# Shared-key attention on one core: value products of two key blocks issued together

**Trace summary.** One profiled execution on the slowest core, in us unless ns is written; L12 is line 12 of the kernel. 1 busy time (PEld: TensorE's weight loads), 2 busy tenths in 40 slices (PEclk: granted clock), 3 DMA queues, 4 the chain that ended last, 5 costly groups with the idle time before them and its releaser, 6 DMA issues.

```text
span 1795.5 us, 25372 instructions
## 1 busy us (share of the span) xinstructions
PE 1652.9 (92%) x9788; PEld 985.1 (55%) x9788; DVE 1042.1 (58%) x1863; ACT 766.0 (43%) x1757; POOL 408.7 (23%) x456
## 2 busy tenths in 40 slices
PE   7999879999999999699997888986999999979998
PEld 4666544433333335445564455764777777764556
DVE  4666577787787772343444863325777787942222
ACT  3421235666767776222111121115677767731110
POOL 2321000001100000220000037703555555630000
PEclk9998879999999999889998999988999999999999
DMA  5000220000000002010000030000000020000000
GB/s 173 2 7 15 57 72 2 1 2 1 1 2 1 1 1 99 1 49 0 1 0 15 1 117 1 1 0 6 7 1 7 1 80 1 1 1 0 12 12 24
DMA packets 28360, 34.95 MB, mean 19 GB/s; under 512 B 5713, under 2 KB 24722, under 8 KB 27730
## 3 DMA queue, kind: packets, MB, share of 16 engines
q1 hardware_dynamic: 28242, 33.35, 5.9%
HBM read 23.74 MB, written 2.10 MB: 14 GB/s over the span
## 4 chain that ended last, share of the span: by engine, by line
PE 80%; DVE 11%; POOL 3%; ACT 3%; issue 3%; DMA 0%; SPq 0%; POOLq 0%; DVEq 0%; ACTq 0%
PE PS L1155 8%; PE PS L1142 7%; PE PS L1114 6%; PE PS L1396 6%; PE PS L1402 6%; PE PS L2234 6%; PE PS L1417 5%; DVE arena L1320 3%; PE PS L2223 3%; PE PS L2201 3%; PE PS L1898 2%; PE PS L1881 2%; PE PS L339 2%; PE PS L2177 2%; PE PS L1191 2%
## 5 line engine op out<-in xcount | busy, mean ns | idle before, releaser
L1244 ACT ACTIVATE arena<-PS 128x512 f32<-128x512 f32 (+3 forms) x640 | 319.7, 534 | 176.0 <-PE PS L1142 77.7
L1320 DVE TENSOR_REDUCE arena<-PS 128x1 f32<-128x1024 f32 (+7 forms) x320 | 330.0, 1061 | 97.5 <-PE PS L1116 69.8
L1142 PE MATMUL PS<-arena 99*128 99x512 bf16 (+3 forms) x640 | 205.9, 353 | 1.4 <-ACT arena L1244 1.0
L1114 PE MATMUL PS<-arena 96*128 96x512 bf16 (+3 forms) x640 | 178.9, 358 | 18.3 <-DVE arena L1320 17.5
L190 POOL TENSOR_TENSOR rstd<-ve,mhalf 128x4 f32<-128x4 f32 x32 | 32.3, 1008 | 602.9 <-DVE ve L218 602.8
L185 ACT ACTIVATE XT<-PS 128x1024 f32<-128x1024 f32 x32 | 32.8, 1024 | 282.6 <-PE PS L178 282.6
L1155 PE MATMUL PS<-arena 128*32 128x512 f32 (+3 forms) x1280 | 150.5, 542 | 2.8 <-ACT arena L1250 1.7
L1142 PEld LDWEIGHTS PS<-arena 99*128 99x128 bf16 x640 | 60.7, 99 | 147.4 <-ACT arena L1244 115.9
L1396 PE MATMUL PS<-XT,arena 128*128 128x512 f32 x256 | 122.7, 602 | 5.7 <-DVE R L200 3.5
L2336 ACT ACTIVATE arena<-arena 128x128 f32<-128x128 f32 x256 | 122.7, 484 | 1.4 <-DVE arena L2513 1.4
L1402 PE MATMUL PS<-XT,arena 128*128 128x512 f32 x256 | 121.5, 597 | 0.0
(11 more groups left out here) (239 smaller groups left out, 2825.5 us busy)
## 6 DMA issues: line engine op xcount, KB each, us to landing
arena<-arena SPq DMA_DIRECT2D x55, 128.0 KB, 2.4
XT<-in_L_attn_xT SPq DMA_DIRECT2D x4, 512.0 KB, 7.7
X<-in_L_attn_x SPq DMA_DIRECT2D x4, 512.0 KB, 9.2
arena<-in_L_attn_out_w SPq DMA_DIRECT2D x1, 2048.0 KB, 7.2
out<-X SPq DMA_DIRECT2D x4, 512.0 KB, 2.9
arena<-in_dmask SPq DMA_DIRECT2D x1, 1024.0 KB, 5.6
arena<-in_L_ffn_W_up SPq DMA_DIRECT2D x1, 1024.0 KB, 5.5
arena<-in_L_ffn_W_gate SPq DMA_DIRECT2D x1, 1024.0 KB, 7.7
```

Source lines behind the costliest of these rows:

```text
L1114: last = pe.matmul(flat[:, o:o + w], q, a.KS[0:SROWS, CH * kc:CH * kc + w], start=True, stop=kc < c)
L1142: last = pe.matmul(PS[:, b, lo:CH], a.KS[0:rows, P * j:P * (j + 1)], a.QS[0:rows, G1 * g + r, CH * c + lo:CH * (c + 1)], start=True, stop= ...
L1244: act.activation(a.PB[:, n % 3, r, lo:CH], PS[:, 4 + x % 3, lo:CH], ACT.Exp, scale=D0 ** -0.5).then_inc(a.e2, 1)
L1320: dve.tensor_reduce(dst, src, AX.X, ALU.max, negate=True).then_inc(a.m1, 1)
```

**Starting point.**

- median of 3 runs: 1789.03 us (1788.66 to 1795.54)
- profiled execution: 1797.26 us, its span 1795.5 us
- TensorE matmul busy: 1652.9 us, 92%
- VectorE busy: 1042.1 us, 58%
- ScalarE busy: 766.0 us, 43%
- value products (L1155), 1280 instructions: 150.5 us busy
- scores (L1142), 640: 205.9 us busy
- maxima products (L1114), 640: 178.9 us busy
- exponentials (L1244), 640: 319.7 us busy
- maxima reductions (L1320), 320: 330.0 us busy

**Task.**

```python
q = (x @ Wq).reshape(B, T, H, D)          # H = 16, D = 16, T = 2048 after broadcasting into one sequence
k = x @ Wk                                # one key head for all query heads
v = x @ Wv
scores = jnp.einsum('bihd,bjd->bhij', q, k) / jnp.sqrt(jnp.float32(D))
scores = jnp.where(causal, scores, -jnp.inf)
attn = jax.nn.softmax(scores, axis=-1)
out = jnp.einsum('bhij,bjd->bihd', attn, v).reshape(B, T, C)
return out @ Wo + bo
```

**Modification.** Before, the value products of block n were issued in step n, between the second and the third score product of block n+1. Now even steps issue none, and odd steps issue those of blocks n-1 and n at that place, 16 instructions in a row. The number of blocks of an item is a multiple of four, so a pair never spans two items. Nothing else changes.

```diff
@@ -1207,7 +1207,8 @@
             unit(u)
         if scored:
             score(n + 1, 1)
-        if 0 <= n < P1.nb:
+        if n % 2 == 1 and 0 <= n < P1.nb:
+            value(n - 1)
             value(n)
         if scored:
             score(n + 1, 2)
```

**Effect.** New time over old: 1.0061, so slower.

The change makes the kernel slower by a little: 1802.33 us median of 4 runs (1800.14 to 1802.45) against 1789.22 us (1788.66 to 1795.54), ratio 1.0061, 95% interval 1.0041 to 1.0082. Timed again later it took 1799.19 us (median of 7) against 1789.50 us (of 12), ratio 1.0048 (1.0030 to 1.0066), so 9.7 us more instead of 13.1. The profiled execution took 1802.31 us, its span 1800.5 us; the one of before was 8 us above its median, so the spans differ by 5.0 us only. Within the layer, from the start of the first value products to the start of the last pair's, the traces have 487.2 us before and 495.4 us after, 497.0 us in the second trace of the changed kernel. The two traces of the changed kernel differ in one place: in the third item (item 2, counted from 0) the second one has 3.4 us at half clock, the 1.2 GHz level (0.52 from 276.4 to 279.9 us), and takes 1.6 us longer there.

A forecast was written before the change was run, and what follows sets the result against it. TensorE was taken to set the pace with almost nothing to spare; +6 us for full pairs, +8 less 3 us on the diagonal, +3 us in the last steps and -4 us at the sums gave +10 us: 1799 us, range 1775 to 1815.

The forecast's parts named there:

- A pair saves 0.24 us at the seams: At the borders of the value groups, 0.14 us of a group and 0.10 us at the next score: 19 us over 80 pairs.
- The fourth maxima product behind a pair waits for the second reduction: Behind a pair, it reuses the second one's banks: period 5.92 us against 5.79, +6 us over 40 pairs.
- On the diagonal VectorE is idled by 0.6 us: On the diagonal, a longer supply hole idles VectorE in 14 pairs, +8 us; the short pairs give 3 us back.
- The last steps lose 3 us to ScalarE: In the last steps, which ScalarE bounds, the change loses about 3 us.
- The first value product of an item no longer waits for the copy of the sums: At the start of a head group, the wait for the eviction of the sums goes: 6.6 us, of which 4 us counted.

**Why the prediction was right, and where its terms were off.**

The forecast was slightly slower, 1799 us out of 1775 to 1815, and 1802.33 us was measured. The main cause is the one it named: TensorE executes in order, two value groups back to back leave VectorE without maxima products, and the ring of two bank pairs then makes TensorE wait for the reductions, which costs more than the cheaper seams give. The number that shows it: with reductions of 128 columns instead of 256 to 1024 the same pairing made the kernel 11.4 us faster (1763.15 to 1751.77 us), with full ones 13.1 us slower (1789.22 to 1802.33 us; 9.7 us when timed again, 1789.50 to 1799.19), and with exponentials cut to 128 columns still 6 us slower (1783.96 to 1789.91 us). The difference of that last case says that ScalarE has a smaller part in it, some 3 us of the 10 by the times of the layer.

The steps one by one:

- A pair saves 0.24 us at the seams between the f32 value products and the bf16 products around them, 19 us over 80 pairs. Right: two groups take 1.85 us against 1.98 us which is 0.13 us, and one score less in two blocks takes 0.32 us instead of 0.22, so 0.23 us in all. The value products lost 17.1 us of busy time (150.5 to 133.4). It is a gross saving; none of it was left at the end.
- The fourth maxima product behind a pair waits for the second reduction, so that the time from pair to pair is 5.92 us against 5.79 us. Right as a mechanism: that unit took 0.61 us out of a wait instead of 0.43 us, the next pair began 3.91 or 4.09 us behind the end of the last one where 4.07 us was forecast, and the times from pair to pair in an item of 16 blocks were 5.75, 5.94 and 6.21 us where they had been 5.68, 5.79 and 5.79. But in the first two intervals of an item, which are longer for other reasons already, they did not grow (6.38 against 6.39, 6.55 against 6.61 us), and in the sixth they shrank (6.18 against 6.31 us). Over the six intervals of full blocks of an item of 16 blocks the mean growth is 0.07 us, not 0.15: this term of +6 us was too large by about half.
- On the diagonal VectorE is idled by 0.6 us in the first pair and the short pair gives back 0.2 us. The sum of 0.4 us per item is near what was measured (+0.47 us in items of 16 blocks, 4.88 to 5.12 and 4.69 to 4.92 us; +0.67 us in the first two items of 12), the split is not: both intervals grew.
- The last steps lose 3 us to ScalarE. Too large as a net loss: the last two items, of 16 blocks each, lost 0.3 and 1.0 us. That it was ScalarE's is shown by exponentials of 128 columns, with which pairing made them 0.9 and 0.1 us shorter.
- The first value product of an item no longer waits for the copy of the sums out of its bank, worth 4 us. This step failed. The wait is gone from the value products (6.5 us of load idle and 1.7 us of matmul idle before, none after), but the copy has 1.1% of the chain before and after: it now delays exponentials that a later score waits for. With pairs and reductions of 128 columns the chain reads 0.59 us of the copy, 0.99 us of two exponentials, then the score. A wait that leaves its instruction has not left the chain.
- What the sum left out: the stretches in which more than two maxima units are issued in a step (24 units in 8 steps at items 6 and 7, 32 in 12 at items 10 and 11). There a step has up to three reductions, and the pairs cost 2.2 and 2.7 us, half of the 9.8 us by which the layer grew. That it is the reductions is seen in item 6: the pairs made it longer with full reductions (27.8 to 30.8 us) and not with those of 128 columns (25.7 to 25.4 us). In items 0 to 3, two of which have four units in some steps, the differences go both ways (+2.7 and -2.5 us in neighbours) and add up to +0.7 us.

So the total of +10 us met the measured +13 us (9.7 us when timed again) with terms that erred on both sides: too much for full blocks and the last steps, nothing for the dense stretches, and a gain of 4 us that did not come. The direction follows from the mechanism; that the number came so near is in part luck.

In the Trainium skill, the page "TensorE: Matmul & The Clock Gate", section "The mechanism", says that matmuls start and end strictly in program order. The trace agrees: in the changed kernel the score at 617.81 us stood behind a unit that waited until 617.20 us. The same page, section "Step-by-step: what each phase is for", says that the drain of one matmul is hidden behind the next and is paid only by one that stands alone. The trace agrees in kind: a unit of two 512-column products takes 0.43 us in a full queue and 0.61 us out of a wait.

**What to carry to other kernels.**

Before products are gathered to save seams on the engine that sets the pace, count for each engine that this engine feeds how long it gets nothing, and how much work it holds in its ring: here a ring of two units of about 1.1 us each could not cover 1.85 us without supply plus the way to the next unit. A saving of 0.23 us in a pair is lost by one wait that empties the pipeline (0.18 us) and a few tenths of idle time on a consumer that is busy for 80% (VectorE from 300 to 640 us before the change: 79%). When a maxima unit was put between the two value groups to mend VectorE's hole, ScalarE's grew from 1.54 to 2.23 us and the kernel took 1802.98 us beside 1799.19 us, so every order has to be reckoned for all consumers. And before two traces are compared to a few us, look at the granted clock of the same stretch in both: 3.4 us at half clock made 1.6 us here, a sixth of the effect.

**What was not expected of the hardware.**

A group of four f32 value products (eight instructions) takes 0.99 us in the chain for 512 columns. A second group right behind the first adds 0.86 us, four times 512 columns at 2.4 GHz (0.853 us): the part that does not depend on columns, 0.14 us, is seen once in the row of 16 instructions and not at the border between the groups, although all four column strips get new weights there. With a unit between the groups, that unit costs 0.54 us in the chain with its masked part (0.44 us between bf16 products in the same trace), the second group 0.99 us again, and the score behind it 0.34 us (0.22 us elsewhere). So in these traces the price is paid at both borders where f32 products on column strips and bf16 products on the whole array meet.
